# Moving the last softmax row sums from VectorE to ScalarE's accumulators

### What does this kernel compute?

```python
sim = einsum('bhid,bhjd->bhij', fq(q, dq), fq(k, dk)) * SCALE     # 16 heads of 16 features
attn = softmax(sim, axis=-1)
out = einsum('bhij,bhjd->bhid', fq(attn, dw), fq(v, dv))
...
x = _attn(h1, h1, ...) + x        # self-attention
x = _attn(h2, context, ...) + x   # cross-attention
x = a * gelu(g) @ ff_w2 + ff_b2 + x
```

### Which lines change?

The table is gone, each exponential accumulates its row sum, and VectorE takes the reciprocals without a reduction and without the wait for it.

```diff
-ACT_SUMS = (2, 2, 2, 2, 1, 1, 1, 0, 1, 1, 1, 0, 1, 1, 1, 2)
...
                 for h in range(4 * q, 4 * q + 4):
-                    kw = {"accum_out": total[:, r, h:h + 1]} if q >= 2 - ACT_SUMS[t] else {}
                     last = act.activation(ex[:, r, h * P:(h + 1) * P], S[:, 2 * r + q, (h % 4) * P:(h % 4 + 1) * P],
-                                          ACT.Exp, bias=shift[:, r, h:h + 1], scale=scale_reg[att], **kw)
+                                          ACT.Exp, bias=shift[:, r, h:h + 1], scale=scale_reg[att],
+                                          accum_out=total[:, r, h:h + 1])
                 last.then_inc(exp_done, 1)
...
-            def row_sum(it, t):
+            def sum_inverse(it, t):
                 n, r = it.duo(t), t % 2
                 dve.wait_ge(exp_done, (n + 1) * 2)
-                m = 8 - 4 * ACT_SUMS[t]
-                if m:
-                    dve.tensor_reduce(total[:, r, 0:m], heads(ex[:, r, 0:m * P]), AX.X, ALU.add).then_inc(total_done, 1)
-
-            def sum_inverse(it, t):
-                n, r = it.duo(t), t % 2
-                if ACT_SUMS[t] < 2:
-                    dve.wait_ge(total_done, total_count(it, t))
 
                 wait(dve, norm_done, n - 1)
                 dve.reciprocal(inv_total[:, r, :], total[:, r, :]).then_inc(inv_done, 1)
...
-                        row_sum(b1, t1)
                         sum_inverse(b1, t1)
```

More of the change, by code:

```diff
@@ L234, in build @@
         max_done = sem("max_done"); shift_done = sem("shift_done"); exp_done = sem("exp_done")
-        total_done = sem("total_done"); inv_done = sem("inv_done"); norm_done = sem("norm_done")
+        inv_done = sem("inv_done"); norm_done = sem("norm_done")
         pt_in = [sem(f"pt_in{r}") for r in range(2)]; o_done = sem("o_done")
@@ L969, in body @@
                         if sums_within(it, t) and j == (SUM_BEFORE[t], jobs[-1][1] if t == 15 else 0):
-                            row_sum(it, t)
                             sum_inverse(it, t)
```

### Where does the old version spend its time?

The page is one execution under the profiler, slowest core; times in us unless marked ns, Lnnn a source line. Parts: engine busy times, 40 slices in busy tenths (PEclk is TensorE's granted clock), DMA queues, the critical chain, the costliest instruction groups (busy, mean ns, idle before and its releaser), DMA issues.

```text
span 2895.9 us, 65784 instructions
## 1 busy us (share of the span) xinstructions
PE 2588.4 (89%) x16476; PEld 1926.7 (67%) x16476; DVE 2195.9 (76%) x4384; ACT 2200.2 (76%) x8062; POOL 2262.5 (78%) x4582
## 2 busy tenths in 40 slices
PE   5679999999999999999999999999999999999888
PEld 4446666666666666766666666666666667676666
DVE  4777778787777888777878777778777777877752
ACT  3577788777788877788887778787778887787752
POOL 3697878887788887788888877888888888788841
PEclk8679999999999999999999999999999999999999
DMA  4243333333333333333333333333333333333311
GB/s 114 55 77 73 72 77 73 74 74 80 72 71 75 72 74 81 74 70 80 70 75 74 78 69 77 70 73 74 83 75 70 81 69 71 77 73 73 66 34 30
DMA packets 617875, 209.88 MB, mean 72 GB/s; under 512 B 548304, under 2 KB 617296, under 8 KB 617296
## 3 DMA queue, kind: packets, MB, share of 16 engines
q1 hardware_dynamic: 612272, 206.65, 33.4%
q10 hardware_dynamic: 5280, 0.41, 0.2%
HBM read 55.99 MB, written 16.78 MB: 25 GB/s over the span
## 4 chain that ended last, share of the span: by engine, by line
POOL 28%; PE 27%; ACT 19%; issue 15%; DVE 9%; DMA 2%; DVEq 0%; ACTq 0%; POOLq 0%; SPq 0%
POOL pn L997 25%; PE L L452 15%; ACT ex L618 12%; PE L L473 6%; PE L L444 3%; DVE total L804 2%; ACT L618 2%; POOL rstd L1011 2%; DMA pt<-pn 2%; ACT hq_hi L633 2%; PE S L533 1%; PE O L549 1%; DVE hq_lo L842 1%; ACT gelu L646 1%; DVE bn L913 1%
## 5 line engine op out<-in xcount | busy, mean ns | idle before, releaser
L997 POOL TENSOR_SCALAR pn<-ex,inv_total,inv_delta 128x128 uint8<-128x128 f32 x4096 | 1871.7, 475 | 480.4 <-DVE inv_total L812 464.1
L618 ACT ACTIVATE ex<-S,shift 128x128 f32<-128x128 f32 x4096 | 1304.1, 388 | 284.9 <-POOL pn L997 250.4
L780 DVE TENSOR_REDUCE negmax<-S 128x8 f32<-128x1024 f32 x512 | 620.8, 1213 | 220.3 <-PE S L533 220.2
L618 ACT ACTIVATION_READ_ACCUMULATOR ex<-S,shift 128x1 f32 x2432 | 565.8, 233 | 45.9 <-issue 45.9
L473 PE MATMUL L<-w,y 128*128 128x256 f32 x2048 | 474.7, 386 | 3.4 <-DVE xb L887 1.7
L452 PE MATMUL L<-hf_hi,w_hi 128*128 128x512 f32 x1024 | 439.5, 429 | 9.5 <-ACT gelu L646 4.6
L473 PEld LDWEIGHTS L<-w,y 128*128 128x128 f32 x2048 | 390.1, 194 | 57.1 <-DVE xb L887 3.1
L452 PE MATMUL L<-hf_lo,w_hi 128*128 128x512 f32 x1024 | 405.7, 396 | 0.0
L452 PE MATMUL L<-hf_hi,w_lo 128*128 128x512 f32 x1024 | 404.7, 395 | 0.0
L804 DVE TENSOR_REDUCE total<-ex 128x4 f32<-128x512 f32 (+1 forms) x352 | 272.6, 774 | 74.7 <-ACT ex L618 72.7
L549 PE MATMUL O<-pt,vp 128*32 128x128 f16 x4096 | 214.7, 225 | 98.2 <-DMA pt<-pn 94.2
(11 more groups left out here) (106 smaller groups left out, 4133.2 us busy)
## 6 DMA issues: line engine op xcount, KB each, us to landing
xin<-in_x SPq DMA_DIRECT2D x32, 512.0 KB, 3.7
xr<-in_x SPq DMA_DIRECT2D x32, 512.0 KB, 3.7
xin<-in_ctx SPq DMA_DIRECT2D x32, 512.0 KB, 3.7
out<-xb SPq DMA_DIRECT2D x64, 256.0 KB, 2.2
pt<-pn SPq DMA_TRANSPOSE x512, 3.0
y<-in_ff_w SPq DMA_DIRECT2D x2, 1024.0 KB, 6.0
w<-in_ff_w SPq DMA_DIRECT2D x1, 1024.0 KB, 10.1
ex<-in_a_wq SPq DMA_DIRECT2D x1, 256.0 KB, 3.8
```

The lines of the kernel that those rows point to most:

```text
L618: last = act.activation(ex[:, r, h * P:(h + 1) * P], S[:, 2 * r + q, (h % 4) * P:(h % 4 + 1) * P], ACT.Exp, bias=shift[:, r, h:h + 1], sca ...
L780: dve.tensor_reduce(negmax[:, r, :], heads(S[:, 2 * r:2 * r + 2, :].rearrange("p a n -> p (a n)")), AX.X, ALU.max, negate=True).then_inc(m ...
L997: last = pool.tensor_scalar(low[:, h, :, 0], ex[:, r, h * P:(h + 1) * P], inv_total[:, r, h:h + 1], inv_delta[:, 4 * att + 3:4 * att + 4], ...
```

### How long did it take before?

| | |
|---|---|
| time, median of 3 | 2898.58 us (2897.62 to 2902.98) |
| profiled execution: its own time, its span | 2897.67 us, 2895.9 us |
| TensorE (PE) busy | 2588.4 us, 89% |
| VectorE (DVE) busy | 2195.9 us, 76% |
| ScalarE (ACT) busy | 2200.2 us, 76% |
| GpSimd (POOL) busy | 2262.5 us, 78% |
| granted TensorE clock, mean | 0.973 |
| chain that ended last, by engine | POOL 28%, PE 27%, ACT 19%, issue 15%, DVE 9% |

### What happened to the run time?

The edit cost 0.79% of the run time.

The changed kernel takes 2922.33 us (median of 4 runs, 2918.61 to 2924.8); the kernel before takes 2898.17 us. The ratio is 1.0079, 95% interval 1.0061 to 1.0096: 24 us slower.

The account below looks back on a forecast made before the run. The kernel was taken to be bound by different engines in turn. Accumulations around the gelus cost 72 us, earlier reciprocals return 45 us: 27 us slower, 2924 us, 8 times in 10 between 2880 and 2955.

Parts of the forecast that it names:

- the accumulations of steps 7 and 11: Steps 7 and 11, ScalarE ahead of the gelu table load: eight exponentials gain accumulation, 0.75 us a step on the path.
- An accumulation costs ScalarE 0.09 us: ScalarE's exponentials: with accumulation the next starts 0.34 us later instead of about 0.25, a price of about 0.09 us.
- Steps 7 and 8 grow by 0.75 + 0.38 us, steps 11 and 12 likewise: ScalarE around the gelus: added accumulations lengthen the path by 2.26 us for each of 32 groups, 72 us.
- the earlier reciprocal of steps 9 and 13: VectorE behind y, where GpSimd waits: without the sum the reciprocal comes 0.71 us earlier, 1.42 us a group, 45 us.
- In steps 4 to 6 dropping VectorE's sums brings nothing: Steps 4 to 6, where GpSimd is busy without a break: the shorter chain on VectorE brings nothing.
- ScalarE's slack takes most of the work added to it: Steps 4 to 6: ScalarE's slack absorbs most of the longer chain of accumulating exponentials.

### Why was the prediction right?

The kernel got 24 us slower; 26 us had been forecast (2924 us, measured 2922.33). The main cause is the one the prediction named: the accumulations of steps 7 and 11, which stand on ScalarE right ahead of the table load and the gelus that TensorE waits for. With these two steps alone changed, the kernel took 2938.71 us beside 2901.83 us, 37 us slower, more than the whole change costs.

- *An accumulation costs ScalarE 0.09 us, not the 0.23 us of its read.* It holds. Exponentials with accumulation start 0.34 to 0.35 us apart, those without 0.25, and eight of them put the table load of step 7 2.97 us behind the first exponential instead of 2.19.
- *Steps 7 and 8 grow by 0.75 + 0.38 us, steps 11 and 12 likewise, and the earlier reciprocal of steps 9 and 13 returns 0.71 us.* The balance forecast for each pair is 0.42 us, and the traces show it: in the passes of the loop in which TensorE kept its clock of 2.4 GHz, the stretch from step 7 to step 11 takes 21.63 us in the kernel before and 22.05 in the changed kernel, the one from 11 to 15 takes 21.70 and 22.13.
- *The terms were priced as if they added up; taken alone they do not.* With the sums of steps 8 and 12 alone moved the kernel lost 25 us, as forecast (24). But those of steps 7 and 11 alone cost 37 us where 48 were forecast. At a kept clock their two stretches grew by 0.76 and 0.70 us, close to the 0.75 forecast for each, but a fall of the clock, which costs the kernel before 0.86 us, cost this one 0.2. The sums of steps 9 and 13 alone brought 15 us where 45 were forecast. In this run the first stretch gained its 0.7 us (20.93 us instead of 21.63 at a kept clock), the second only 0.45, as its gelus then waited for TensorE; 0.19 us a pass were lost at the loop's jump back, and some 0.36 us to TensorE's clock, which fell to 1.2 GHz in 20 of 24 passes instead of 8.
- *In steps 4 to 6 dropping VectorE's sums brings nothing, and ScalarE's slack takes most of the work added to it.* For the sums it holds: at a kept clock the changed kernel takes 31.87 us from step 1 to the next step 7 instead of 31.80, and ScalarE's total wait for GpSimd ahead of exponentials fell from 250.4 to 171.8 us. But over all passes the stretch grew by 0.49 us (31.87 to 32.36), some 14 us in 28 passes, and the cause is a term that the prediction does not have, the clock. It fell to 1.2 GHz in this stretch in 15 of 24 passes instead of 8; sixteen products of a feed-forward part then took 5.31 us instead of 3.62 in the pass shown. In the kernel before, part of what a fall cost came out later, as 22.28 us from step 7 to 11, so over the whole pass the falls added 0.23 us, about 6 us in all. Why they became more frequent stays open.
- *Not in the prediction at all: the place of VectorE's code.* The removed instructions shortened and moved VectorE's loop. In the kernel before, VectorE sat idle 0.73 us on average behind the jump back of a pass, most likely waiting for instructions; in the changed kernel it does not, and the stretch from step 15 to step 1 is 0.21 us shorter, about 6 us over 28 passes. That this wait depends on place and not on work is shown by the changed kernel with 41 idle semaphore increments ahead of its loop: 2976.6 us instead of 2922.33.

So the main path was priced rightly, and that the total came within 2 us is in part luck: the two gelu stretches cost 0.85 us a pass, some 24 us in 28 passes, and the two terms that the prediction left out, about 6 us more for the clock and 6 us less at the jump back, cancel.

### What carries over to other kernels?

Price a moved operation by the distance between the starts on the engine that receives it, and at the place where that engine is waited for: 16 accumulations a group ahead of the gelus cost 37 us, while 20 in steps with slack cost about 3 us once the jump back of the loop was left out. A gain on one path is worth only what the next engine leaves of it, so terms measured alone need not sum to the whole (here 75 us against 24). With a loop in the program, look at the jump back in every trace before crediting a change: idle instructions ahead of VectorE's loop took 35 us off the stretch around the jump back in one kernel and added 54 us to it in another, without touching its work. And compare passes at the same granted clock: a mean over all passes put 0.49 us on steps that had lost 0.07.

### What did the runs show of the hardware that was not expected?

A loop can wait in each pass, most likely for its own instructions, depending on where it lies. With 231 idle increments ahead of VectorE's loop one kernel went from 2930.21 to 2905.55 us and its instruction packets from 301 to 168; with 41 ahead of it another went from 2922.33 to 2976.6 us and from 167 to 302 packets, VectorE idling 0.85 and 1.89 us in the pass shown. The count of packets alone does not tell: three kernels with 166 of them waited behind the jump all the same (0.67 to 0.75 us on average). The Trainium skill's page "Runtime: NRT & Kernel Launch", section "Instruction fetch mechanics", says that a taken branch whose target is not among the two pages of instructions held forces a fetch before execution goes on. The trace agrees as to the wait behind the branch (no instruction for 2.8 us in the pass shown, 0.85 us of it idle ahead of VectorE's first vector work of the new pass). The same section calls the cost of running over a page's end mostly hidden. The second wait, 1.89 us, came two vector instructions behind the jump with no other branch ahead of it; if it was such an end, it was not hidden here. Which page boundary lay where was not measured.

An accumulating exponential of 128x128 starts the next one 0.34 to 0.35 us later, one without 0.25 us, although the profile's page lists the read of the accumulator at 239 ns: the read runs beside the exponentials, and busy sums of such rows overstate what they cost.

TensorE's granted clock differs from pass to pass of one loop. In all eight traces nearly every fall to 1.2 GHz within the loop comes 13 to 15 us behind step 1, and how often it comes differs between kernels that do the same products: in 5 to 24 of 24 passes. A faster kernel can have more of them. With the sums of steps 9 and 13 alone moved the kernel took 2887.12 us with falls in 20 passes, where the kernel before had 8.
